# One static plan for the gated attention of both images: projections, keys, values and gates become jobs between the pairs of key tiles

## The chip, the cores and the metric

The kernel runs on one core of a Trainium2 chip. The metric is the time of one execution on the device, in microseconds (us). The core has five engines, each with its own list of instructions, taken in order: TensorE (PE, matrix multiplication), VectorE (DVE), ScalarE (ACT), GpSimd (POOL) and SyncE (SP, which here only issues transfers). They meet through semaphores: an instruction waits until a counter has reached a value, and another engine's instruction raises it.

## What is computed

The model is one block of a vision tower on two images of 64 x 64 tokens with 64 channels (4096 tokens an image): a token embedding, a gated attention, a causal attention and a mixture of experts. The change touches the gated attention alone. With x the normed rows of one image, its reference is

```
uv = silu(xn @ W_uv + b_uv)                 # xn: x scaled to unit mean square, times g
u, v, base = uv[:, :128], uv[:, 128:256], uv[:, 256:]
q = base * gamma[0] + beta[0]
k = base * gamma[1] + beta[1]
attn = square(relu(q @ k.T / sqrt(128)))    # 4096 x 4096, no softmax
out = (u * (attn @ v)) @ W_o + b_o          # added to the block's input h
```

There is no softmax, so the sum over keys needs no maximum and no second pass. After it the mean and the variance of each new row are computed for the next stage's norm.

## The kernel before, in words

Precision is kept near float32 with PE's 32-bit type fp32r by splitting each operand into a rounded part and the rest (hi and lo) and adding three products: hi x hi, hi x lo, lo x hi.

Each image is cut into 8 chunks of 512 tokens. A loop over the two images holds two stages, one behind the other.

*Projection* (a loop over 8 chunks). For each chunk: `split` (DVE, L659 to L664) scales the rows and splits them; `turn` (PE, L453) transposes them; `take_rows` (DVE, L671) copies the result out of PSUM; `project_base_u` (PE, L458) makes base and u, and `project_v` (PE, L471) the values in 8 matmuls of 128 columns; ACT takes Silu of base (L556), u (L558) and v (L563) and copies q and v into their hi parts (L560, L565); DVE makes q (L676), adds the values' bias (L682) and subtracts the rests qlo and Vlo (L689, L692); POOL makes the keys (L603 to L608). The buffers of this stage lie in those of the next: four PSUM banks and the `attn` and `gated` tiles are shared, so the stages can't overlap. At its end POOL adds the output bias `bo` to the image's rows (L612), and DVE's attention waits for that.

*Attention* (a loop over 8 query blocks of 512, each over 16 pairs of key tiles of 128). PE's `scores` (L495 to L497) makes a pair's scores in 6 matmuls of 512 columns; ACT takes relu (L572) and square (L574); DVE's `remainder` rounds them to `attn_hi` (L717) and subtracts `attn_lo` (L721); PE's `weigh_values` (L506, L507 on hi, L510 on lo) adds attn @ v into one PSUM bank in 6 matmuls. The order on PE is weigh(p), scores(p + 3). Scores have two PSUM slots, `attn` and `attn_lo` two buffers, `attn_hi` four. At a block's end DVE's `gate` (L728) multiplies by u, PE's `project_out` (L518) applies W_o, DVE's `add_y` (L734) adds the result to the rows, and POOL computes their mean and variance in 19 small operations (L618 to L631) during the next block.

Of the kernel before, what the change touches and what calls it, by code (L numbers as in the profile page):

```python
# [30 lines left out]
P = 128  # L31
# [3 lines left out]
CH = 512  # L35
# [320 lines left out]

def gated_attention(nc, H, XC, scale, ident, weights):

    PAIRS = BT // 2
    AHEAD = 3
    SLOTS = 4
    LASTQ = CHUNKS - 1
    with ExitStack() as ctx:  # L370
# [5 lines left out]
        warm = m.sb("warm", [P, 1])  # L376
        xn = m.sb("xn", [P, CT, C])
        pair = m.sb("pair", [P, CT, 2 * C])
        qhi = m.sb("qhi", [P, SEQ], F32R)
        qlo = m.sb("qlo", [P, SEQ], F32R)  # L380
        khi = m.sb("khi", [P, SEQ], F32R)
        klo = m.sb("klo", [P, SEQ], F32R)
        Vhi = m.sb("Vhi", [P, BT, GH], F32R)
        Vlo = m.sb("Vlo", [P, BT, GH], F32R)
        uT = m.sb("uT", [P, SEQ])
# [5 lines left out]
        square = m.sb("square", [P, CT, C])  # L391
# [3 lines left out]

        xT = attn_hi[:, 0, 0:CH]
        base, vb = attn[:, 0, 0:CH], attn[:, 0, CH:2 * CH].rearrange("p (t c) -> p t c", c=GH)
        q, k = attn[:, 1, 0:CH], attn[:, 1, CH:2 * CH]
        vs = gated[:].rearrange("p (t c) -> p t c", c=GH)
# [3 lines left out]
        pBase, pU, pV, pT = pS[:, 0, :], pS[:, 1, :], pS[:, 2, :], pS[:, 3, :]  # L403

        split_done = m.sem("split_done")
        pair_made = m.sem("pair_made")
        xT_ready = m.sem("xT_ready")
        xT_made = m.sem("xT_made")
        base_ready = m.sem("base_ready")
        u_ready = m.sem("u_ready")  # L410
        v_ready = m.sem("v_ready")
        vb_made = m.sem("vb_made")
        vs_made = m.sem("vs_made")
        vhi_made = m.sem("vhi_made")
        vlo_made = m.sem("vlo_made")
        base_made = m.sem("base_made")
        u_made = m.sem("u_made")
# [3 lines left out]
        k_made = m.sem("k_made")  # L421
# [11 lines left out]
        pool_chain = m.sem("pool_chain")  # L433

        pe_gate, act_gate, dve_gate, pool_gate = (m.sem(f"{e}_gate") for e in ("pe", "act", "dve", "pool"))
        block = ctx.enter_context(nc.Block())

        @block.tensor
        def _(pe):
            def gated_wait(sem, value):  # L440
                pe.wait_ge(sem, value)
                pe.sem_inc(pe_gate, 1)
# [3 lines left out]
            with pe.Fori(0, BATCH) as b:  # L446
                n0 = b * CHUNKS

                def turn(c):
                    gated_wait(pair_made, n0 + c + 1)  # L450
                    gated_wait(xT_made, n0 + c + 1)
                    for t in range(CT):
                        last = pe.transpose(pT[:, t * P:(t + 1) * P], pair[:, t, :], ident[:])  # L453
# [1701 lines left out]
```

## Time and profile before

| what | us |
|---|---|
| three runs | 2300.85, 2301.51 (median), 2303.61 |
| the profiled execution's own time | 2300.17 |
| its span, first to last instruction | 2298.4 |
| PE busy in the span | 2051.2 (89%) |
| DVE, ACT, POOL busy | 1566.7, 1391.8, 637.7 |
| gated attention, projection of image 0 | 82.7 to 140.4 |
| its attention | 140.4 to 503.4 |
| projection of image 1 | 503.4 to 557.0 |
| its attention | 557 to 920 |
| the last rows' mean and variance on POOL | 920.4 to 929.5 |
| attn_lo on DVE (L721): min, median, max of 256 | 1.215, 1.226, 1.256 |
| function tables loaded by ACT in this stage | 2 of 1.28 each, at 82.70 and 497.33 |

Everything behind 930 (causal attention, routing, experts) is the same in both kernels. The views of the profile name a group by the line, the engine, the operation and the tiles it writes and reads. PEld is PE's loading of the stationary operand, which overlaps the matmuls. PEclk is the share of full speed that the chip granted PE: 1.00 is 2.4 GHz, 0.50 is 1.2 GHz. A matmul's shown duration holds its way through the array; the distance from one start to the next is what it costs in a dense stream.

### The profile page before, as it was taken

Reading aid. Unit: us, or ns where it says so; the run is one execution under the profiler, and the core shown is the slowest. Engines: PE = TensorE matmul, PEld = TensorE weight load, DVE = VectorE, ACT = ScalarE, POOL = GpSimd, SP = SyncE. Lnnn points to the kernel's source line nnn. Section 1 sums busy time; section 2 is a strip of 40 time slices with the busy share of each in tenths; the row PEclk is TensorE's granted clock in tenths of the full one; section 3 lists DMA queues with packets and bytes.
Section 4 is the critical chain, followed back from the end, with each engine's and each line's share of the span. In section 5 each row is a group of like instructions: output and inputs, shape, how many; then the busy total and the mean of one; then the engine's idle time right before and its main releaser. Section 6 shows DMA issues by size and latency. Waiting matters only on the chain. (4 is left out here: it accounts for less than half of the span.)

```text
span 2298.4 us, 34531 instructions
## 1 busy us (share of the span) xinstructions
PE 2051.2 (89%) x10692; PEld 1188.0 (52%) x10692; DVE 1566.7 (68%) x1968; ACT 1391.8 (61%) x2106; POOL 637.7 (28%) x789
## 2 busy tenths in 40 slices
PE   5479999987999999388999999999999998589998
PEld 2368888875888887233333333232233333456655
DVE  4667777766777776578787788776766652676665
ACT  4357777755777776134656666767777676234443
POOL 3222342244222422513222220000000000057775
PEclk9579999987999999589999999999999999589999
DMA  3000000000000000100000000000000000277774
GB/s 85 0 1 0 0 0 0 0 0 0 0 0 0 0 0 0 34 22 11 15 8 15 18 8 9 1 8 8 1 8 8 8 15 1 68 166 180 175 168 102
DMA packets 40652, 65.59 MB, mean 29 GB/s; under 512 B 17091, under 2 KB 28003, under 8 KB 40547
## 3 DMA queue, kind: packets, MB, share of 16 engines
q1 hardware_dynamic: 39827, 64.09, 11.9%
q8 instruction: 62, 1.02, 0.2%
q14 instruction: 43, 0.35, 0.1%
q10 hardware_dynamic: 720, 0.13, 0.0%
HBM read 52.10 MB, written 2.36 MB: 24 GB/s over the span
## 5 line engine op out<-in xcount | busy, mean ns | idle before, releaser
L1424 DVE TENSOR_REDUCE ca.peaks<-ca.pM 128x2 f32<-128x1024 f32 (+3 forms) x576 | 627.7, 1132 | 253.9 <-PE ca.pM L1152 136.0
L1320 ACT ACTIVATE ca.probs<-ca.pS 128x512 f32<-128x512 f32 (+3 forms) x1152 | 591.5, 559 | 273.5 <-PE ca.pS L1171 200.9
L1171 PE MATMUL ca.pS<-ca.QT,ca.KT 99*128 99x512 bf16 (+3 forms) x1152 | 422.2, 372 | 34.9 <-ACT ca.probs L1320 30.8
L1152 PE MATMUL ca.pM<-ca.KT,ca.QT 96*128 96x512 bf16 (+3 forms) x1152 | 382.8, 373 | 30.1 <-DVE ca.peaks L1424 23.2
L572 ACT ACTIVATE ga.attn<-ga.pS 128x1024 f32<-128x1024 f32 x256 | 263.6, 1030 | 156.1 <-PE ga.pS L497 139.2
L721 DVE TENSOR_TENSOR ga.attn_lo<-ga.attn,ga.attn_hi 128x1024 fp32r<-128x1024 f32 x256 | 314.0, 1226 | 35.5
L717 DVE CAST ga.attn_hi<-ga.attn 128x1024 fp32r<-128x1024 f32 x256 | 179.0, 699 | 165.5 <-ACT ga.attn L574 165.5
L1191 PE MATMUL ca.pO<-ca.probs,ca.VA 128*32 128x512 f32 (+3 forms) x2304 | 290.7, 577 | 0.0
L574 ACT ACTIVATE ga.attn<-ga.attn 128x1024 f32<-128x1024 f32 x256 | 271.6, 1061 | 30.1
L1171 PEld LDWEIGHTS ca.pS<-ca.QT,ca.KT 99*128 99x128 bf16 x1152 | 110.6, 98 | 344.0 <-ACT ca.probs L1320 308.4
L1373 POOL TENSOR_TENSOR ca.squares<-all.XC 128x256 f32<-128x256 f32 x16 | 9.8, 613 | 768.7 <-DVE all.XC L1462 768.7
L1884 POOL TENSOR_TENSOR ex.hidden<-ex.part,ex.act 128x512 f32<-128x512 f32 (+1 forms) x128 | 181.8, 1435 | 129.2 <-DVE ex.part L2002 108.0
L495 PE MATMUL ga.pS<-ga.qhi,ga.khi 128*128 (+1 forms) x512 | 201.3, 393 | 13.6 <-DVE ga.Vlo L692 13.6
L506 PE MATMUL ga.pO<-ga.attn_hi,ga.Vhi 128*128 128x512 f32 x512 | 200.8, 392 | 1.4 <-DVE ga.attn_hi L717 1.3
L497 PE MATMUL ga.pS<-ga.qhi,ga.klo 128*128 (+1 forms) x512 | 200.7, 392 | 0.0
L496 PE MATMUL ga.pS<-ga.qlo,ga.khi 128*128 (+1 forms) x512 | 200.6, 392 | 0.0
L507 PE MATMUL ga.pO<-ga.attn_hi,ga.Vlo 128*128 128x512 f32 x512 | 199.3, 389 | 0.0
L1854 ACT ACTIVATE ex.act<-ex.pA 128x512 f32<-128x512 f32 (+1 forms) x176 | 105.3, 599 | 152.5 <-PE ex.pA L1756 148.6
L1152 PEld LDWEIGHTS ca.pM<-ca.KT,ca.QT 96*128 96x128 bf16 x1152 | 110.5, 100 | 143.8 <-issue 51.6
L2002 DVE TENSOR_TENSOR ex.part<-ex.pB,ex.wb 128x512 f32<-128x512 f32 (+1 forms) x176 | 118.8, 687 | 88.0 <-issue 62.5
L510 PE MATMUL ga.pO<-ga.attn_lo,ga.Vhi 128*128 128x512 f32 x512 | 158.2, 390 | 0.8 <-DVE ga.attn_lo L721 0.8
L618 POOL COPY ga.rows<-all.H 128x256 f32 x16 | 13.4, 838 | 476.7 <-DVE all.H L734 476.7
(254 smaller groups left out, 2836.9 us busy)
## 6 DMA issues: line engine op xcount, KB each, us to landing
ex.wb<-wd SPq DMA_DIRECT2D x48, 320.0 KB, 8.9
ex.wb<-wd SPq DMA_DIRECT2D x24, 512.0 KB, 9.0
ex.wb<-wd SPq DMA_DIRECT2D x16, 448.0 KB
ex.wb<-wd SPq DMA_DIRECT2D x40, 128.0 KB
tok.x<-x SPq DMA_DIRECT2D x16, 256.0 KB, 8.4
ca.QT<-ca.QP SPq DMA_DIRECT2D x32, 96.0 KB, 2.3
ca.QT<-ca.QP SPq DMA_DIRECT2D x32, 64.0 KB, 2.1
out<-all.H SPq DMA_DIRECT2D x8, 256.0 KB, 2.8
```

The source lines that it names most:

```text
L495: pe.matmul(out, khi[:, kt], qhi[:, qs], start=True, stop=False)
L496: pe.matmul(out, khi[:, kt], qlo[:, qs], start=False, stop=False)
L497: last = pe.matmul(out, klo[:, kt], qhi[:, qs], start=False, stop=True)
L506: pe.matmul(pO[:], Vhi[:, 2 * p + j, :], hi, start=p == 0 and j == 0, stop=False)
L572: act.activation(attn[:, slot % 2, :], banks, ACT.Relu).then_inc(relu_made, 1)
L574: act.activation(attn[:, slot % 2, :], attn[:, slot % 2, :], ACT.Square).then_inc(squared, 1)
L721: dve.tensor_tensor(attn_lo[:, p % 2, :], attn[:, p % 2, :], attn_hi[:, p % SLOTS, :].bitcast(F32), ALU.subtract).then_inc(lo_made, 1)
L1152: last = pe.matmul(pM[:, h, 0:keys], QT[0:STACK, n % 3, h, t * P:(t + 1) * P], KT[0:STACK, b, h // 2, c * CH:c * CH + keys], start=True, s ...
L1171: last = pe.matmul(pS[:, h % 2, q0:CH], KT[:, b, h // 2, (c * CT + t) * P:(c * CT + t + 1) * P], QT[:, n % 3, h, q0:CH], start=True, stop= ...
L1191: last = pe.matmul(pO[VW * h:VW * h + VW, q0:CH], VA[:, b * BT + c * CT + t, h // 2, :], probs[:, e % 2, h, q0:CH], start=u == 0, stop=u = ...
L1320: act.activation(probs[:, e % 2, hh, q0:CH], pS[:, hh % 2, q0:CH], ACT.Exp, scale=float(HD) ** -0.5).then_inc(probs_made, 1)
L1424: dve.tensor_reduce(peaks[:, t, 2 * k:2 * k + 2, c:c + 1].rearrange("p h c -> p (h c)"), pM[:, 2 * k:2 * k + 2, 0:keys], AX.X, ALU.max).th ...
```

## The change: what it does, and the diff

The two loops become one list made ahead, `gated_plan`. An entry ("tick") g has three parts: the pair to be weighed now (g, counted through both images, 256 in all), the pairs whose scores are to be made ahead (g + 3), and jobs. The opening has three entries without a pair to weigh: they handle the first three chunks of image 0 and the first three score pairs. All other chunks of image 0 are jobs of its first query block; the chunks of image 1 (rows, base and keys) are jobs of image 0's eight blocks, one chunk in each, and its values are jobs of the last of them. Queries and gates are no longer made for a whole image ahead: query n is a job 8 ticks before its block, gate n one in tick 4 of it. The statistics of a block are a job of tick 3 of the next one, the addition of `bo` one of tick 6, and for image 1 of the last block of image 0.

Every engine goes through the same list. In one tick PE does weigh(g), scores(g + 3), and then its part of the jobs (in the first tick of a block the scores come first, and `project_out` of the block before stands behind the weighing). ACT does relu and square of pair g + 3 and then its part of the jobs. DVE does the remainder of pair g + 1 and then its part. POOL has only jobs.

The split of the rows moves from DVE to POOL. The values' bias is added by a matmul of a row of ones instead of by DVE. Jobs have two PSUM banks of their own in turn (`pX`), so `scores` keeps four; `attn_hi` has three buffers instead of four; keys of both images have their own place, queries two buffers of one block, u one. The waits are constants instead of registers, since nothing is a loop.

```diff
+AHEAD = 3
+ALL_PAIRS = BATCH * CHUNKS * PAIRS
+
+
+def pair_of(g):
+
+    block, p = divmod(g, PAIRS)
+    return *divmod(block, CHUNKS), p
+
+
+def gated_plan():
+
+    last = BATCH * CHUNKS
+    jobs = [[] for _ in range(ALL_PAIRS + 1)]
+    opening = [(None, [], [("split", 0), ("split", 1), ("rows", 0), ("base", 0), ("query", 0), ("rows", 1), ("value", 0),
+                           ("split", 2), ("base", 1), ("rows", 2)]),
+               (None, [0, 1], [("value", 1), ("base", 2), ("split", 3)]),
+               (None, [2], [])]
+    for i in range(CHUNKS - 3):
+        jobs[2 * i].append(("rows", i + 3))
+        jobs[2 * i + 1].append(("base", i + 3))
+        if i + 4 < CHUNKS:
+            jobs[2 * i].append(("split", i + 4))
+    for c in range(2, CHUNKS):
+        jobs[2 * c - 3].append(("value", c))
+    jobs[6].append(("add", 0))
+    for c in range(CHUNKS):
+        first = c * PAIRS
+        at = 6 if c else PAIRS - 3
+        jobs[first + at - 2].append(("split", CHUNKS + c))
+        jobs[first + at].append(("rows", CHUNKS + c))
+        jobs[first + at + 2].append(("base", CHUNKS + c))
+        jobs[(CHUNKS - 1) * PAIRS + 2 * c + 3].append(("value", CHUNKS + c))
+    jobs[(CHUNKS - 1) * PAIRS + 1].append(("add", 1))
+    for n in range(last):
+        jobs[n * PAIRS + 4].append(("gate", n))
+        if n:
+            jobs[n * PAIRS - 8].append(("query", n))
+            jobs[n * PAIRS + 3].append(("stats", n - 1))
+    jobs[ALL_PAIRS].append(("stats", last - 1))
+    ticks = [(g if g < ALL_PAIRS else None, [g + AHEAD] if g + AHEAD < ALL_PAIRS else [], jobs[g])
+             for g in range(ALL_PAIRS + 1)]
+    return opening + ticks
...
+    SLOTS = 3
...
+    TURNS = [job for _, _, jobs in PLAN for job in jobs if job[0] in ("rows", "base", "query", "gate", "value")]
+    TURN = {job: i for i, job in enumerate(TURNS)}
+    TAKEN = [sum((other[0] == "rows") == (job[0] == "rows") for other in TURNS[:i + 1]) for i, job in enumerate(TURNS)]
...
+            def turn_rows(n):
+                turn_free(("rows", n))
+                pe.wait_ge(pair_made, ORDER["split"][n] + 1)
+                out = bank(("rows", n))
+                for t in range(CT):
+                    last = pe.transpose(out[:, t * P:(t + 1) * P], pair[:, n % 2, t, :], ident[:])
+                last.then_inc(turn_ready, 1)
+
+            def project(kind, n, col):
+                turn_free((kind, n))
+                wait_taken(pe, TURN["rows", n])
+                pe.wait_ge(split_done, 1)
+                for w in (whi, wlo):
+                    last = pe.matmul(bank((kind, n)), w[:, col:col + GH], xT[:, n % CHUNKS, :], start=w is whi, stop=w is wlo)
+                last.then_inc(turn_ready, 1)
+
+            def project_values(n):
+                turn_free(("value", n))
+                wait_taken(pe, TURN["rows", n])
+                pe.wait_ge(split_done, 1)
+                pe.wait_ge(bias_made, 1)
+                out = bank(("value", n))
+                pe.matmul(out.rearrange("p (t c) -> p t c", c=GH), ones[:], bcast(bvrow[:], 1, CT), start=True, stop=False,
+                          skip_group_check=True)
...
+            for now, ahead, jobs in PLAN:
+                opens = now is not None and now and now % PAIRS == 0
+                if now is None or opens:
+                    for g in ahead:
+                        scores(g)
+                if now is not None:
+                    weigh_values(now)
+                    if opens:
+                        project_out(now // PAIRS - 1)
+                    else:
+                        for g in ahead:
+                            scores(g)
+                elif jobs and jobs[0][0] == "stats":
+                    project_out(BLOCKS_ALL - 1)
+                for kind, n in jobs:
+                    if kind == "rows":
+                        turn_rows(n)
+                    elif kind in ("base", "query"):
+                        project(kind, n, 2 * GH)
+                    elif kind == "gate":
+                        project(kind, n, 0)
+                    elif kind == "value":
+                        project_values(n)
...
+            def take_query(n):
+                wait_ready(act, ("query", n))
+                if n:
+                    act.wait_ge(qlo_made, n)
+                act.activation(q[:], bank(("query", n)), ACT.Silu, bias=bcol[:, 2:3]).then_inc(taken_by_act, 1)
+                act.wait_ge(q_made, n + 1)
+                if n >= 2:
+                    act.wait_ge(scores_ready, (n - 1) * PAIRS)
+                act.activation(qhi[:, n % 2, :], q[:], ACT.Copy).then_inc(qhi_made, 1)
+
+            def take_gate(n):
+                wait_ready(act, ("gate", n))
+                if n:
+                    act.wait_ge(gated_made, n)
+                act.activation(u[:], bank(("gate", n)), ACT.Silu, bias=bcol[:, 0:1]).then_inc(taken_by_act, 1)
+
+            def take_values(n):
+                b, c = divmod(n, CHUNKS)
+                wait_ready(act, ("value", n))
+                i = ORDER["value"][n]
+                if i:
+                    act.wait_ge(vlo_made, i)
+                act.activation(vs[:].rearrange("p t c -> p (t c)"), bank(("value", n)), ACT.Silu).then_inc(taken_by_act, 1)
+                wait_taken(act, TURN["value", n])
+                if b:
+                    act.wait_ge(pairs_summed, (CHUNKS - 1) * PAIRS + 2 * c + 2)
+                act.activation(Vhi[:, c * CT:(c + 1) * CT, :], vs[:], ACT.Copy).then_inc(vhi_made, 1)
...
+            for now, ahead, jobs in PLAN:
+                for g in ahead:
+                    relu_square(g)
+                for kind, n in jobs:
+                    if kind == "base":
+                        take_base(n)
...
+            def split(n):
+                i = ORDER["split"][n]
+                if i:
+                    pool.wait_ge(pair_made, i)
+                pool.tensor_tensor(xn[:], XC[:, tiles_of(n), :], bcast(scale[:, tiles_of(n)], 2, C), ALU.mult).then_inc(xn_made, 1)
+                if i >= 2:
+                    wait_ready(pool, ("rows", n - 2))
+                pool.wait_ge(xn_made, i + 1)
+                pool.tensor_copy(pair[:, n % 2, :, 0:C].bitcast(F32R), xn[:]).then_inc(xhi_made, 1)
+                pool.wait_ge(xhi_made, i + 1)
+                pool.tensor_tensor(pair[:, n % 2, :, C:2 * C], xn[:], pair[:, n % 2, :, 0:C],
+                                   ALU.subtract).then_inc(pair_made, 1)
+
+            def make_keys(n):
+                b, c = divmod(n, CHUNKS)
+                i = ORDER["base"][n]
+                own = slice(c * CH, (c + 1) * CH)
+                wait_taken(pool, TURN["base", n])
+                pool.tensor_scalar(base[:], base[:], gb[:, 1:2], gb[:, 3:4], ALU.mult, ALU.add).then_inc(k_affine, 1)
+                pool.wait_ge(k_affine, i + 1)
+                pool.tensor_copy(khi[:, b, own], base[:]).then_inc(khi_made, 1)
+                pool.wait_ge(khi_made, i + 1)
+                pool.tensor_tensor(klo[:, b, own], base[:], khi[:, b, own].bitcast(F32), ALU.subtract).then_inc(k_made, 1)
...
+            def take_rows(n):
+                wait_ready(dve, ("rows", n))
+                if n >= CHUNKS:
+                    for kind in ("value", "query", "gate"):
+                        wait_ready(dve, (kind, n - CHUNKS))
+                dve.tensor_copy(xT[:, n % CHUNKS, :], bank(("rows", n))).then_inc(taken_by_dve, 1)
+
+            def make_query(n):
+                own = q[:]
+                wait_taken(dve, TURN["query", n])
+                dve.tensor_scalar(own, own, gb[:, 0:1], gb[:, 2:3], ALU.mult, ALU.add).then_inc(q_made, 1)
+                dve.wait_ge(qhi_made, n + 1)
+                dve.tensor_tensor(qlo[:, n % 2, :], own, qhi[:, n % 2, :].bitcast(F32), ALU.subtract).then_inc(qlo_made, 1)
+
+            def value_rest(n):
+                c = n % CHUNKS
+                own = slice(c * CT, (c + 1) * CT)
+                dve.wait_ge(vhi_made, ORDER["value"][n] + 1)
+                dve.tensor_tensor(Vlo[:, own, :], vs[:], Vhi[:, own, :].bitcast(F32), ALU.subtract).then_inc(vlo_made, 1)
+
+            def remainder(g):
+                dve.wait_ge(squared, g + 1)
+                if g >= SLOTS:
+                    dve.wait_ge(pairs_summed, g - SLOTS + 1)
+                dve.tensor_copy(attn_hi[:, g % SLOTS, :], attn[:, g % 2, :]).then_inc(hi_made, 1)
+                if g and g % PAIRS == 0:
+                    gate(g // PAIRS - 1)
+                if g >= 2:
+                    dve.wait_ge(pairs_summed, g - 1)
+                dve.wait_ge(hi_made, g + 1)
+                dve.tensor_tensor(attn_lo[:, g % 2, :], attn[:, g % 2, :], attn_hi[:, g % SLOTS, :].bitcast(F32),
+                                  ALU.subtract).then_inc(lo_made, 1)
...
+            for now, ahead, jobs in PLAN:
+                if now is None and ahead and ahead[-1] == AHEAD - 1:
+                    remainder(0)
+                elif now is not None:
+                    if now + 1 < ALL_PAIRS:
+                        remainder(now + 1)
                     else:
-                        remainder(qb + 1, 0, lambda: gate(qb))
-                        remainder(qb + 1, 1)
-                    add_y(qb)
-
-                gated_wait(bo_added, b + 1)
-                remainder(0, 0)
-                remainder(0, 1)
-                with dve.Fori(0, LASTQ) as qb:
-                    query_block(qb, False)
-                query_block(LASTQ, True)
+                        gate(BLOCKS_ALL - 1)
+                    if now and now % PAIRS == 1:
+                        if now > PAIRS:
+                            add_y(now // PAIRS - 1)
+                elif jobs and jobs[0][0] == "stats":
+                    add_y(BLOCKS_ALL - 1)
+                for kind, n in jobs:
+                    if kind == "rows":
+                        take_rows(n)
+                    elif kind == "query":
+                        make_query(n)
+                    elif kind == "value":
+                        value_rest(n)
 
 
 def normed_input(nc, XC, scale, next_weights):
```

## Rows read from the trace of the kernel before

**Rows 1.** Windows by stage: busy us of each engine, then granted clock.
```profile
82.70:140.40 57.70, 34.27 (x129) 28.71 (x129) 39.84 (x66) 26.85 (x42) 28.05 (x25) 0.56 0.00 0
140.40:503.40 363.00, 360.06 (x1600) 295.94 (x1600) 253.69 (x272) 269.02 (x258) 99.79 (x133) 0.99 0.00 0
503.40:557.00 53.60, 32.40 (x128) 26.77 (x129) 37.79 (x64) 25.37 (x40) 32.30 (x44) 0.63 0.00 0
```

**Rows 2.** Timeline of one steady pair: start, us, engine, line, operation [idle before <- releaser].
```profile
182.50 0.39 PE L497 MATMUL ga.pS<-ga.qhi,ga.klo 128*128 x1
...
183.09 1.03 ACT L572 ACTIVATE ga.attn<-ga.pS 128x1024 f32<-128x1024 f32 x1 [0.52 <-PE ga.pS L497]
...
184.24 1.06 ACT L574 ACTIVATE ga.attn<-ga.attn 128x1024 f32<-128x1024 f32 x1
...
185.56 0.69 DVE L717 CAST ga.attn_hi<-ga.attn 128x1024 fp32r<-128x1024 f32 x1 [0.66 <-ACT ga.attn L574]
...
186.40 1.23 DVE L721 TENSOR_TENSOR ga.attn_lo<-ga.attn,ga.attn_hi 128x1024 fp32r<-128x1024 f32 x1
...
188.17 0.39 PE L506 MATMUL ga.pO<-ga.attn_hi,ga.Vhi 128*128 128x512 f32 x1
```

**Rows 3.** Waits, 140 to 920 us: us in total, times, longest.
```profile
ACT ga.attn L572 <- DVE ga.attn_lo L721: 16.7, 16, 1.1
DVE ga.gated L728 <- PE ga.pO L510: 15.5, 16, 1.0
```

**Rows 4.** Timeline of the first image's projection, first chunks.
```profile
86.17 1.09 PE L453 MATMUL ga.pS<-all.ident,ga.pair 128*128 128x128 f32 x4 [21.32 <-DVE ga.pair L664]
...
87.51 0.69 DVE L671 CAST ga.attn_hi<-ga.pS 128x512 fp32r<-128x512 f32 x1 [1.68 <-PE ga.pS L453]
...
90.08 0.69 ACT L556 ACTIVATE ga.attn<-ga.pS,gw.cols 128x512 f32<-128x512 f32 x1 [5.88 <-PE ga.pS L458]
...
91.03 0.55 DVE L676 TENSOR_SCALAR ga.attn<-ga.attn,gw.cols 128x512 f32<-128x512 f32 x1 [1.71 <-ACT ga.attn L556]
...
95.58 0.63 ACT L565 ACTIVATE ga.Vhi<-ga.gated 128x512 f32 x1 [0.21 <-ACT ga.gated L563]
...
96.48 0.69 DVE L692 TENSOR_TENSOR ga.Vlo<-ga.gated,ga.Vhi 128x512 f32 x1 [0.15 <-issue]
```

**Rows 5.** Timeline, PE alone, end of the second projection, high clock.
```profile
550.78 0.28 PE L471 MATMUL ga.pS<-ga.whi,ga.attn_hi 128*128 128x128 f32 x1
550.89 0.27 PE L471 MATMUL ga.pS<-ga.wlo,ga.attn_hi 128*128 128x128 f32 x1
```

**Rows 6.** Timeline, POOL alone: statistics of two neighbouring blocks, first and last operations.
```profile
417.27 0.89 POOL L618 COPY ga.rows<-all.H 128x256 f32 x1 [27.09 <-DVE all.H L734]
...
434.42 0.34 POOL L631 COPY all.scale<-ga.mean 128x4 f32 x1 [0.24 <-POOL ga.mean L629]
...
461.85 0.89 POOL L618 COPY ga.rows<-all.H 128x256 f32 x1 [27.08 <-DVE all.H L734]
```

**Rows 7.** Timeline at the end of the first projection.
```profile
134.81 4.49 POOL L612 TENSOR_TENSOR all.H<-all.H,gw.bo 128x2048 f32 x1
134.93 4.92 DVE L692 TENSOR_TENSOR ga.Vlo<-ga.gated,ga.Vhi 128x512 fp32r<-128x512 f32 x1 [1.21 <-ACT ga.Vhi L565]
```

**Rows 8.** Timeline of PE: first scores of image 0, fourth pair's end, image 1.
```profile
140.40 0.77 PE L495 MATMUL ga.pS<-ga.qhi,ga.khi 128*128 128x512 f32 x1 [8.22 <-DVE ga.Vlo L692]
...
144.77 0.39 PE L496 MATMUL ga.pS<-ga.qlo,ga.khi 128*128 128x512 f32 x1
...
149.86 0.39 PE L497 MATMUL ga.pS<-ga.qhi,ga.klo 128*128 x1
...
557.01 0.77 PE L495 MATMUL ga.pS<-ga.qhi,ga.khi 128*128 128x512 f32 x1 [5.39 <-DVE ga.Vlo L692]
```

**Rows 9.** Windows of 0.5 us at the end of image 0's attention.
```profile
500.00:500.50 0.50, 0.48 (x2) 0.05 (x1) 0.00 (x0) 0.00 (x0) 0.00 (x0) 1.00 0.00 0
...
503.00:503.50 0.50, 0.00 (x0) 0.00 (x0) 0.39 (x1) 0.00 (x0) 0.00 (x0) 0.63 0.00 0
```

More of the change, by code:

```diff
@@ new lines, in scores @@
+            def scores(g):
+                b, qb, p = pair_of(g)
+                n = b * CHUNKS + qb
+                if p == 0:
+                    pe.wait_ge(qlo_made, n + 1)
+                if qb == 0 and p % 2 == 0:
+                    pe.wait_ge(k_made, ORDER["base"][b * CHUNKS + p // 2] + 1)
+                if g >= 2:
+                    pe.wait_ge(relu_made, g - 1)
+                for j in range(2):
+                    keys = slice((2 * p + j) * P, (2 * p + j + 1) * P)
+                    out = pS[:, 2 * (g % 2) + j, :]
+                    pe.matmul(out, khi[:, b, keys], qhi[:, n % 2, :], start=True, stop=False)
+                    pe.matmul(out, khi[:, b, keys], qlo[:, n % 2, :], start=False, stop=False)
+                    last = pe.matmul(out, klo[:, b, keys], qhi[:, n % 2, :], start=False, stop=True)
+                last.then_inc(scores_ready, 1)
@@ new lines, in weigh_values @@
+            def weigh_values(g):
+                b, qb, p = pair_of(g)
+                n = b * CHUNKS + qb
+                if p == 0 and n:
+                    pe.wait_ge(gated_made, n)
+                if qb == 0 and p % 2 == 0:
+                    pe.wait_ge(vlo_made, ORDER["value"][b * CHUNKS + p // 2] + 1)
+                pe.wait_ge(hi_made, g + 1)
+                for j in range(2):
+                    hi = attn_hi[:, g % SLOTS, j * CH:(j + 1) * CH]
+                    pe.matmul(pO[:], Vhi[:, 2 * p + j, :], hi, start=p == 0 and j == 0, stop=False)
+                    pe.matmul(pO[:], Vlo[:, 2 * p + j, :], hi, start=False, stop=False)
+                pe.wait_ge(lo_made, g + 1)
+                for j in range(2):
+                    last = pe.matmul(pO[:], Vhi[:, 2 * p + j, :], attn_lo[:, g % 2, j * CH:(j + 1) * CH],
+                                     start=False, stop=p == PAIRS - 1 and j == 1)
+                last.then_inc(pairs_summed, 1)
@@ new lines, in project_out @@
+            def project_out(n):
+                pe.wait_ge(gated_made, n + 1)
+                if n:
+                    pe.wait_ge(h_made, n)
+                for t in range(CT):
+                    last = pe.matmul(pY[:, t * C:(t + 1) * C], gated[:, t * P:(t + 1) * P], wo[:], start=True, stop=True)
+                last.then_inc(y_ready, 1)
+            for now, ahead, jobs in PLAN:
[21 more added lines that the diff above has]
+                        project_values(n)
```

391 lines of the change are left out of this document (124 added, 267 removed).

## The prediction

> **What bounds the kernel now.** I read the stretches by stage first [rows 1]. The reader is to see two kinds of stretch. In attention (140.4 to 503.4 us, and again from 557) TensorE (PE) is busy 360 of 363 us at a granted clock of 0.99. In the two projections (82.7 to 140.4 and 503.4 to 557) it is busy 60% at 0.56 to 0.63, and no engine is full: each waits for the next one's result. So PE's stream bounds attention, and a chain over four engines bounds the projections. Then I read one steady pair of key tiles [rows 2], because the change puts new work between pairs, and then the waits [rows 3].
>
> The steady pair gives the timetable on which the rest stands. Call zero the moment when PE has issued the last score matmul of a pair (182.50 + 0.23 = 182.73; from 182.50 to 188.17 are 25 matmuls, 0.227 each, so a pair of 12 is 2.72). Relu starts at +0.36, square ends at +2.57, DVE's attn_hi runs from +2.83 to +3.52, attn_lo from +3.67 to +4.90. PE wants attn_hi at +5.44 (188.17) and attn_lo four matmuls later, at +6.35. The slack is 1.9 us for attn_hi and 1.3 for attn_lo (0.15 from DVE to PE). ACT never runs ahead: relu starts right behind the scores. Whatever holds DVE for over 2 us between two pairs therefore stops PE. The waits show such a hold: the gate waits for PE up to 1.0 us, 16 times, and ACT then waits up to 1.1 us for attn_lo behind it [rows 3]; that is short enough for PE not to stop.
>
> **The change part by part.**
>
> *Opening.* The first image now needs three chunks, not eight, before its first pair. The same steps, with their distances from the first image's projection [rows 4]: the block starts at 82.7; POOL splits chunk 0 (three operations on 256 elements; its copy of that size takes at most 0.89 beside a busy DVE [rows 6]; I take 2.1 in all) to 85.1; four cold transposes 1.09; DVE's copy ends at 87.3; ACT's first Silu starts 1.88 behind it, 89.2. Query and keys of chunk 0 are done at about 93.5, chunk 1's rows are taken at 94.6, its base and chunk 2's rows leave PE at 96.8. Two score pairs, ten matmuls of them at the low clock, end at 101.2; value 1, base 2 and the third pair at 104.1. ACT, in order, has relu and square of two pairs, then Silu and copy of value 1, by 105.8; DVE subtracts the value rest and only then makes attn_hi of pair 0, 107.4. The fourth score pair ends at about 110.7, against 150.1 now [rows 8]. Gain 39, bounds 30 and 44.
>
> *Between the images.* Scores of the second image start 416.6 us behind those of the first [rows 8]. Eight blocks are 8 x 44.58 = 356.6 (block to block, the statistics' first copy [rows 6]). The other 60.0 (drain, projection, refill) go: gain 60.
>
> *PE's jobs inside attention.* Transposes cost 0.11 each at the high clock (half of L453's cold 0.22), projections of 512 columns 0.227 per matmul, value matmuls of 128 columns 0.11 [rows 5]. 13 chunks of rows x 0.44, 13 bases x 0.45, 14 values x (8 x 0.11 + 0.23 for the bias), 15 queries and 16 gates x 0.45: 5.7 + 5.9 + 15.5 + 14.0 = 41. PE is full there, so all of it is on the path.
>
> Without new waits that would be -39 - 60 + 41 = -58. But the jobs have waits, and each engine takes its list in order.
>
> *Queries.* In tick T, ACT does relu and square of pair T+3 and then the job; DVE does its remainder of pair T+1 and then the job. So make_query stands in front of remainder(T+2), and waits for ACT, which is a pair and a half further on. With zero as above for pair T+3: ACT is free at 2.57, Silu to 3.3 (0.69); DVE's affine, 0.25 later, 3.6 to 4.1; ACT's copy 4.3 to 4.95 (0.63); DVE's qlo 5.15 to 5.85 (0.69, as Vlo) [rows 4]; then attn_hi of T+2, 5.9 to 6.6 instead of 0.1 to 0.8, and attn_lo to 7.95. PE wants that attn_hi at 0.45 + 2.72 = 3.17 and gets it at 6.75: 3.6 us. It wants attn_lo at 7.65 and gets it at 8.1: 0.45. Lost: 4.0 us, and nothing is left over for the pairs after. With a base in the same tick ACT has one Silu more and POOL's key operations stand beside DVE's: 4.5. Queries 9 to 15 cost 7 x 4.0 = 28, queries 2 to 8 cost 7 x 4.5 = 31.
>
> *Values.* The same place, shorter: Silu to 3.3, copy 3.5 to 4.15, Vlo to 5.0, attn_hi of T+2 to 5.75, PE wants it at 1.1 + 2.72 = 3.8 and gets it at 5.9; with attn_lo 2.6 us. Eight in the last block of image 0: 21.
>
> *First block.* Bases and values share the odd ticks, rows the even ones. The first such tick loses 2.4, the next ones 3.1 (ACT's relu then waits for attn_lo), query 1 in between 4.6, the last value 2.6; POOL's addition of the bias holds DVE once (below), about 3. Together 25.
>
> *Rows of image 1.* Alone they are covered: the transposes are done at 0.6, DVE's copy ends at 1.4, attn_hi of T+2 at 2.1, wanted at 3.2. But POOL now does the split, behind the statistics of the block before: these take 17.5 us beside a busy DVE (417.27 to 434.76 [rows 6]) and start about 6.4 after the third score pair of the block; the rows of tick 6 are wanted at 20.5 on that count, statistics and split end at about 24.2. PE waits 3.7 us, in blocks 1 to 6 (in block 7 the values have slowed PE enough): 22.
>
> *Addition of the bias.* It leaves the path before each image, where it held DVE's last subtraction for 4.92 us instead of 0.69 [rows 7, 4] and PE with it (inside the 39 and 60 above), and lies beside attention, where it can hold a remainder once: 4.5 less the slack, 2 for the second one.
>
> *POOL's other new operations.* The long addition held DVE [rows 7]; beside the short statistics DVE's attn_lo was hardly longer (the table of the profile: 1.226 us median, 1.256 at most). I take 0. If each of 26 splits and key makings (2 to 3 us) held DVE for half its length, it would be 30 before slack: the upper bound. The Trainium skill speaks for that bound (SBUF — State Buffer, Who interferes with whom): VectorE and GpSimd share a port pair, whichever starts first keeps it for the whole instruction, and a DVE operation with two SBUF inputs or in its two-port mode is blocked meanwhile. By that rule alone the sum would be up to 30 higher; the trace agrees for the addition and not, so far, for the statistics.
>
> *Clock.* PE now has pauses of 3.6 us. After the first image the dense matmuls end at 500.5, eight small ones follow at 501.6, and at 503.0 the granted clock falls [rows 9]; from rest, ten score matmuls from 140.40 to 144.77 took 0.437 each instead of 0.227 [rows 8]: 2.1 us a fall. The pauses of the queries and the rows are 21 and each as long as that stretch; I count half of them as falls, 22, with 0 and 70 (values too) as bounds.
>
> *Other edits.* The bias of the values as a matmul row, the unrolled loops, and SLOTS = 3: nothing. The matmul spacing is the same in code with fixed addresses, and weigh(T-1), for which attn_hi of T+2 waits, is done long before. ACT keeps 0.5 us a pair free, so a lone gate or base delays nothing.
>
> Waits: 28 + 31 + 21 + 25 + 22 + 2 = 129. Sum: -58 + 129 + 22 = +93 on the profiled execution's 2300.17 (span 2298.4 and 1.8 around it): 2393; the median of the runs lies 1.3 above it: 2394.
>
> **Rivals.**
>
> *The handshakes are covered.* If DVE and ACT met in a job without holding the next remainder, only the -58 would stay: 2242. The point of decision is 58 us over 29 queries and values: below 2.0 us each the kernel is faster. For it: DVE and ACT are idle over a quarter of attention [rows 1]. Against: idle time is not order, and the gate's wait does hold what stands behind it [rows 3]. With waits of half my size: 2300 - 58 + 65 + 11 = 2318, still slower.
>
> *The clock falls in every pause*, those of the values too, 33 in all: 2372 + 70 = 2442. For it: the fall at 503.0 after a weaker pause. Against: the clock stayed up through the gaps of 0.4 to 1.1 us at 497 to 500.
>
> *It doesn't fall at all*: 2372 (2300 + 71, and 1.3).
>
> *POOL becomes the bound of the first block*: 5 more chunks x (split and keys, 5 us alone, 10 stretched as the statistics are) = 50 against the 5 x 10.5 that I give these ticks. It is even now; each 10% more costs 5 us: 2400 and above.
>
> **How the numbers follow.** Slower through held remainders, with few or some falls of the clock, 2355 to 2420: 0.58. Every pause a fall, or POOL too: 0.13 (2420 to 2445). Waits of half the size, 2308 to 2355: 0.13. Covered, faster: 0.12. Within 0.2% (4.6 us, about what a measurement of this kernel can tell from no change): 0.04. So faster 0.12, same 0.04, slower 0.84. The likeliest is 2394, its own range 2355 to 2420; the range to hold 8 in 10 is 2325 to 2440.
>
> **What would show it.** Right: in the waits, PE's value matmuls wait for attn_hi, in some 30 places, 2 to 4 us each; DVE waits for ACT's Silu and copy in make_query and value_rest; PE waits for pair in blocks 1 to 6; the first weighing is near 107, the gated stage ends near 1015 instead of 920; the clock in attention is below 0.95. Wrong: PE busy over 97% between 110 and the end of the stage, or queries without a pause in front of the weighing two ticks on; then the order of the lists doesn't hold what I say it holds. If the pauses are there and the total is still lower, the gain of the opening or of the seam was mis-sized.

## The result, and the profile after

The changed kernel takes 2354.9 us (median; before 2301.9 beside it): ratio 1.0227, 95% interval 1.0204 to 1.0251, slower by 53 us. The forecast was 2394, range 2325 to 2440. The profiled execution took 2352.42 (span 2350.6).

The median lies on the border between what the forecast called likeliest (2355 to 2420) and its case of waits of half the size (2308 to 2355): 53 us more than before, where it had 92.

The opening first. Timeline of PE, changed kernel: first weighing, last matmul of the fourth score pair, next job.

```profile
105.78 0.47 PE L560 MATMUL ga.pO<-ga.attn_hi,ga.Vhi 128*128 128x512 f32 x1 [1.44 <-DVE ga.attn_hi L777]
...
109.12 0.39 PE L547 MATMUL ga.pS<-ga.qhi,ga.klo 128*128 128x512 f32 x1
112.56 0.63 PE L508 MATMUL ga.pX<-all.ident,ga.pair 128*128 128x128 f32 x4 [3.05 <-POOL ga.pair L677]
```

The fourth pair is issued at 109.3, against 150.1 [rows 8]: 40.7 earlier. All of it is gone at the end of the first block, whose rows DVE adds at 199.52, before at 193.66 (that block holds jobs now, too).

The waits that answer to [rows 3], 112 to 977.8 us: total, times, longest.

```profile
ACT ga.attn L645 <- DVE ga.attn_lo L783: 122.9, 48, 8.0
...
DVE ga.q L763 <- ACT ga.q L616: 58.9, 15, 4.2
PE ga.pO L560 <- DVE ga.attn_hi L777: 57.6, 28, 7.6
DVE ga.Vlo L771 <- ACT ga.Vhi L638: 53.4, 14, 5.1
...
PE ga.pX L508 <- POOL ga.pair L677: 9.2, 7, 3.0
```

A remainder is held when DVE stands in front of it and waits for something else. DVE waits for ACT in 15 queries and 14 values; PE waits behind that for attn_hi, and ACT for attn_lo: the hold runs in a circle. Windows that answer to [rows 1]: two blocks of image 0, the block with the values of image 1, one block of image 1. Columns: busy us of PE, PEld, DVE, ACT, POOL, then granted clock.

```profile
199.50:253.20 53.70, 48.28 (x212) 39.37 (x211) 35.27 (x39) 35.79 (x37) 18.83 (x27) 0.97 0.00 1
412.10:464.60 52.50, 48.44 (x212) 39.49 (x211) 34.25 (x39) 35.70 (x37) 17.02 (x25) 0.97 0.00 1
521.90:593.70 71.80, 65.06 (x281) 47.38 (x279) 38.95 (x46) 43.16 (x51) 14.67 (x25) 0.95 0.00 1
695.30:743.60 48.30, 46.03 (x206) 37.54 (x205) 32.74 (x38) 35.07 (x36) 12.50 (x19) 1.00 0.00 1
```

PE, busy 360 of 363 us before, stands still for 2 to 7 us of each block. One query of image 1, which answers to [rows 2] (zero is 764.36 + 0.23 = 764.59):

```profile
764.36 0.40 PE L547 MATMUL ga.pS<-ga.qhi,ga.klo 128*128 128x512 f32 x1
...
764.79 1.02 ACT L645 ACTIVATE ga.attn<-ga.pS 128x1024 f32<-128x1024 f32 x1 [0.60 <-PE ga.pS L547]
...
765.85 1.06 ACT L647 ACTIVATE ga.attn<-ga.attn 128x1024 f32<-128x1024 f32 x1
...
766.81 0.67 ACT L616 ACTIVATE ga.q<-ga.pX,gw.cols 128x512 f32<-128x512 f32 x1
...
767.52 0.55 DVE L763 TENSOR_SCALAR ga.q<-ga.q,gw.cols 128x512 f32<-128x512 f32 x1 [4.00 <-ACT ga.q L616]
...
768.10 0.63 ACT L620 ACTIVATE ga.qhi<-ga.q 128x512 fp32r<-128x512 f32 x1 [0.61 <-DVE ga.q L763]
768.76 0.69 DVE L765 TENSOR_TENSOR ga.qlo<-ga.q,ga.qhi 128x512 fp32r<-128x512 f32 x1 [0.69 <-ACT ga.qhi L620]
769.37 0.69 DVE L777 CAST ga.attn_hi<-ga.attn 128x1024 fp32r<-128x1024 f32 x1
...
770.11 0.50 PE L560 MATMUL ga.pO<-ga.attn_hi,ga.Vhi 128*128 128x512 f32 x1 [2.14 <-DVE ga.attn_hi L777]
```

This is the chain of the prediction, step by step and in its order, from ACT's Silu at +2.22 to PE's weighing at +5.52, where I had some 2.6 and 6.75. Each operation has the duration that I took, within 0.05; the steps between them are shorter.

By stage (starts of DVE's additions of a block's rows, L734 before, L797 after): the last is at 919.60 before and 977.36 after, +57.8. The next stage begins 55.5 later (990.82 against 935.34 for its first POOL operation): POOL's last statistics are 2.3 shorter. At the end of the span it is 52.3. The 3.2 between arise in stages that the change doesn't touch. In the eleven versions with the static plan the stretch from the last addition to the end of the span takes 1371.6 to 1376.4 us though its code is the same, so 3.2 is no more than it varies by; the cause is open.

### The profile page after: what moved, and what is told of

It is laid out like the page before. It is cut to its first block and busy times, and to the rows that moved or that the text cites. A ratio compares the mean times of both kernels' runs of the same rounds, so it can differ in the third digit from the quotient of the medians.

```text
span 2350.6 us, 30094 instructions
## 1 busy us (share of the span) xinstructions
PE 2077.3 (88%) x10740; PEld 1187.2 (51%) x10740; DVE 1557.7 (66%) x1911; ACT 1392.7 (59%) x2120; POOL 646.7 (28%) x837
## 5 line engine op out<-in xcount | busy, mean ns | idle before, releaser
L783 DVE TENSOR_TENSOR ga.attn_lo<-ga.attn,ga.attn_hi 128x1024 fp32r<-128x1024 f32 x256 | 321.9, 1257 | 26.0 <-DVE ga.attn_hi L777 1.4
L777 DVE CAST ga.attn_hi<-ga.attn 128x1024 fp32r<-128x1024 f32 x256 | 192.8, 753 | 114.5 <-ACT ga.attn L647 110.3
L560 PE MATMUL ga.pO<-ga.attn_hi,ga.Vhi 128*128 128x512 f32 x512 | 210.8, 412 | 59.2 <-DVE ga.attn_hi L777 59.1
L545 PE MATMUL ga.pS<-ga.qhi,ga.khi 128*128 128x512 f32 x512 | 205.5, 401 | 0.0
L546 PE MATMUL ga.pS<-ga.qlo,ga.khi 128*128 128x512 f32 x512 | 204.6, 400 | 0.0
L561 PE MATMUL ga.pO<-ga.attn_hi,ga.Vlo 128*128 128x512 f32 x512 | 204.4, 399 | 0.0
L547 PE MATMUL ga.pS<-ga.qhi,ga.klo 128*128 128x512 f32 x512 | 204.0, 398 | 0.0
L564 PE MATMUL ga.pO<-ga.attn_lo,ga.Vhi 128*128 128x512 f32 x512 | 165.7, 406 | 4.8 <-DVE ga.attn_lo L783 2.6
L560 PEld LDWEIGHTS ga.pO<-ga.attn_hi,ga.Vhi 128*128 128x128 f32 x512 | 98.9, 193 | 89.8 <-DVE ga.attn_hi L777 66.1
```

Of the source, the lines that this page charges most:

```text
L545: pe.matmul(out, khi[:, b, keys], qhi[:, n % 2, :], start=True, stop=False)
L546: pe.matmul(out, khi[:, b, keys], qlo[:, n % 2, :], start=False, stop=False)
L560: pe.matmul(pO[:], Vhi[:, 2 * p + j, :], hi, start=p == 0 and j == 0, stop=False)
L561: pe.matmul(pO[:], Vlo[:, 2 * p + j, :], hi, start=False, stop=False)
L783: dve.tensor_tensor(attn_lo[:, g % 2, :], attn[:, g % 2, :], attn_hi[:, g % SLOTS, :].bitcast(F32), ALU.subtract).then_inc(lo_made, 1)
```

## Experiments

My theory: PE's pauses come from the order of the lists. DVE's part of a job stands in front of the next remainder and waits for ACT, which is a pair and a half further on. The rival is load: ACT, POOL and PE have more to do, and the work costs its time wherever it stands. The table has, from each profiled execution, the starts of the additions and the distances between them (blocks of image 0 without POOL's long addition; the one with it; the one with the values of image 1; blocks of image 1 without its first, which still has one value, and its last):

| kernel | median us | first block's rows | image 0 | with addition | with values | image 1 | last rows |
|---|---|---|---|---|---|---|---|
| before | 2301-2302 | 193.66 | 44.55-44.60 | - | - | 44.57-44.60 | 919.60 |
| changed | 2354.9 | 199.52 | 52.46-53.67 | 57.36 | 71.76 | 48.28-49.91 | 977.36 |
| e1 queries later | 2289.0 | 197.28 | 47.32-48.75 | 53.23 | 67.56 | 45.44 | 915.42 |
| e2 values later | 2321.1 | 182.73 | 52.44-55.23 | 57.33 | 59.88 | 48.29-49.92 | 948.24 |
| e3 bias in pieces | 2348.9 | 196.14 | 52.76-55.62 | 53.45 | 72.28 | 48.28-49.93 | 974.30 |
| e4 all later | 2247.4 | 176.21 | 46.70-46.81 | 46.77 | 57.42 | 45.44 | 872.51 |
| e5 and split earlier | 2240.2 | 169.49 | 46.72-46.78 | 46.77 | 57.42 | 45.44 | 865.86 |
| e6 opening whole, in e4 | 2258.3 | 186.50 | 46.73-46.76 | 46.77 | 57.42 | 45.44 | 882.81 |
| e7 opening whole, in changed | 2345.1 | 192.82 | 52.41-56.54 | 57.92 | 71.76 | 48.28-49.89 | 974.58 |
| e8 filled pauses | 2341.5 | 200.09 | 51.33-52.70 | 57.44 | 71.76 | 48.30 | 966.61 |
| e9 seam whole, in e5 | 2273.3 | 172.34 | 45.44-45.47 | 45.44 | 94.96 | 45.44 | 897.03 |
| e10 keys late | 2345.5 | 201.10 | 50.39-54.87 | 56.18 | 70.96 | 48.28-49.90 | 970.41 |

**e1, queries later.**

```diff
             jobs[n * PAIRS - 8].append(("query", n))
+            for later, part in ((2, "q_affine"), (3, "q_hi"), (4, "q_lo")):
+                jobs[n * PAIRS - 8 + later].append((part, n))
```

> The query's steps are parted: ACT's Silu stays where it is, DVE's affine step comes two ticks later, ACT's copy three, DVE's qlo four (the scores want it five ticks later). Theory (order): DVE's two steps stand in front of the next remainder and wait for ACT, which is a pair and a half further on; nothing else makes the pauses. Then the pauses in front of the weighing go in all 15 places, with the low-clock stretch behind them: blocks of image 1 fall from 48.3-49.9 to 45.6, blocks of image 0 from 52.5-53.5 to 47.1 (44.58 + 1.8 of PE's jobs + 0.7 for the rows), 70 us in all, 2285. Rival (load): ACT has only half a microsecond a pair free and POOL's key steps hold DVE, so the work costs PE time wherever it stands: at most a third comes back, 2330 or more.

2289.0, ratio to before 0.9942 (0.9922 to 0.9962). From block 1 on no query has a pause; the blocks of image 1 fall to 45.44. Behind the first block PE waited 45.0 us for attn_hi in the changed kernel (199 to 978 us, 21 times, 7.6 at most); the same line in e1, 197 to 916:

```profile
PE ga.pO L563 <- DVE ga.attn_hi L786: 4.3, 7, 1.0
```

Moving three small operations down their lists is worth 62 us at the end of the stage, and by itself makes it 12 us faster than the kernel before. The work is the same, so it was the order and not the load.

**e2, values later.**

```diff
+        jobs[(CHUNKS - 1) * PAIRS + 2 * c + 4].insert(0, ("v_lo", CHUNKS + c))
```

(Vlo was made in tick + 3; the chunks of image 0 likewise, one tick later.)

> Vlo of a value chunk is made one tick later, behind the remainder that it now precedes. Theory (order): the 8.55 us from value to value in the last block of image 0 become two pairs and PE's job, 5.44 + 1.46 = 6.9, so 12 us there, and about as much for the six values of the first block (gaps of 1.4 to 1.9 and what follows them): 24 in all, 2331. Rival (load): ACT has two more operations in the tick, and relu is late whatever DVE does: under 8 us, 2347 or more.

2321.1, 1.0086 (1.0059 to 1.0113): 34 us off, 29 of them at the end of the stage, 12 in the block with the values as expected, 17 in the first block, where I had 12; block 1 gives 1.6 back.

**e3, the bias in pieces.**

```diff
-    jobs[6].append(("add", 0))
-    jobs[(CHUNKS - 1) * PAIRS + 1].append(("add", 1))
+        jobs[n * PAIRS + 10].append(("add", n))
```

(`add` now adds one chunk.)

> POOL adds the output bias to the rows in 16 additions of one chunk, one a block, instead of two of one image. Theory (shared port): the addition of one image held DVE's attn_hi for 4.9 us; an addition of an eighth, some 0.6 us, lies within DVE's slack. Block 6 falls from 57.4 to 52.5, and the first block by about 3: 8 us, 2347. Rival: the hold comes from the number of places where POOL and DVE meet, not their length: 16 holds cost as much as two, 2355.

2348.9, 1.0209 (1.0190 to 1.0228): 6 us less by the medians, whose intervals overlap, and 3.1 by the last rows; I had 8. The block with the addition loses 3.9, the first block 3.4. But the pauses behind the queries grow from 3.26 to 3.79 beside image 0: the pieces stand two ticks behind a query in POOL's list, right behind the keys, and meet what the query holds up: DVE's attn_hi there takes 1.21 instead of 0.69. Length counts, and place too.

**e4, all three, and splits, rows and bases two ticks later** (`at = 8 if c else PAIRS - 3`).

> The three edits together (query later, value later, bias in pieces), and the rows and bases of image 1 two ticks later in their block, behind POOL's statistics. Theory (order): the gains add up, 70 + 24 + 8 + 4 = 106, to 2249: the time without waits, with PE over 97% busy from the first weighing to the end of the stage. Rival (load): what is taken out of one place turns up in the next, 2300 or more, and no version of this plan beats the kernel before, 2302.

2247.4, 0.9762 (0.9744 to 0.9780). The gains add up, and a little more. By the last rows the three alone give 61.9 + 29.1 + 3.1 = 94.1 us, all together 104.9; of the 10.7 more, 6 are PE's waits for `pair` in blocks 1 to 6, which the later rows take away, and 3 the longer pauses that e3 alone had made. (By the medians: 65.9 + 33.8 + 6.0, and 107.5 together.) One pause of 4.1 us is left, at 110.9, for POOL's split.

**e5, that split earlier.**

```diff
-("split", 2), ("base", 1), ("rows", 2)]),
-               (None, [0, 1], [("value", 1), ("base", 2), ("split", 3)]),
+("split", 2), ("base", 1), ("split", 3), ("rows", 2)]),
+               (None, [0, 1], [("value", 1), ("base", 2)]),
```

> The kernel with queries, values, bias and rows moved (2247), and POOL's split of chunk 3 ahead of the keys of chunk 2, not behind them. In it PE waits 4.1 us for pair at 110.9, and the matmuls behind that are at the low clock. Theory: POOL's list holds the split behind keys that wait for ACT, which has two pairs first; ahead of them it is done in time. Pause and fall go, 4 to 6 us: 2242. Rival: POOL has no time for it at all there (split and keys of three chunks), the wait moves to the keys of chunk 2: 2247.

2240.2, 0.9735 (0.9712 to 0.9758): this version beats both kernels. Windows of it: blocks of image 0, the one with the values, one of image 1.

```profile
169.50:216.30 46.80, 46.80 (x212) 38.36 (x211) 35.68 (x39) 35.69 (x37) 23.57 (x28) 1.00 0.00 1
403.20:450.00 46.80, 46.80 (x212) 38.32 (x211) 35.22 (x39) 35.59 (x37) 19.34 (x26) 1.00 0.00 1
450.00:507.40 57.40, 57.40 (x276) 45.58 (x275) 38.74 (x45) 43.40 (x51) 18.75 (x26) 1.00 0.00 1
645.10:690.50 45.40, 45.40 (x206) 37.65 (x205) 32.60 (x37) 34.95 (x36) 13.32 (x20) 1.00 0.00 1
```

PE never stops and the clock is 1.00, with all of the change's work still in the blocks. That is the rival of covered handshakes, reached: 2240 where the prediction gave it 2242. So close a hit is partly luck: the last rows stand 53.7 earlier than before, where the prediction had 58; the last statistics are 2.3 shorter, and the other 4.8 come from the stretch behind, whose code is the same.

**e6 and e7, the opening whole.** All eight chunks of image 0 ahead of its first pair, in e4 (e6) and in the changed kernel (e7). The lines of e7; in e6 the query's and the values' parts follow them in the list:

```diff
+    whole = [("split", 0), ("split", 1), ("rows", 0)]
+    for c in range(CHUNKS):
+        whole += [("base", c)] + ([("query", 0)] if c == 0 else [])
+        whole += [("rows", c + 1)] if c + 1 < CHUNKS else []
+        whole += [("value", c)]
+        whole += [("split", c + 2)] if c + 2 < CHUNKS else []
+    opening = [(None, [], whole), (None, [0, 1], []), (None, [2], [])]
```

> The kernel with queries, values, bias and rows moved (2247), but with all eight chunks of image 0 projected ahead of its first pair, as in the kernel before; image 1 stays interleaved. Theory (order): with the held remainders gone the early start is worth its 41 us less PE's jobs (14) and what the first block still waits for. In the kernel before the first block's rows are added at 193.7, here at 176.2; without the bias ahead of the pairs (-4) and with gate, query, rows and base in the block (+1.8) that is 15 us lost: 2262. Rival: the first block is bound by POOL, and interleaving its projections gains nothing: 2247.

> The changed kernel itself, its waits left as they are, with all eight chunks of image 0 projected ahead of its first pair. Theory (order): the 41 us of earlier start are all given back inside the first block, in PE's jobs (14) and held remainders: the changed kernel adds the first block's rows at 199.5, the kernel before at 193.7, and this one should at 193.7 - 4 (bias) + 1.8 (jobs) + 4.5 (query 1) + 3 (bias once, inside) = 199: 2355, the same as the changed kernel. Rival: the early start is worth 41 - 14 = 27 net whatever the waits, 2382.

e6 took 2258.3 (0.9802, 0.9784 to 0.9821), 11 more than e4; its first rows are added at 186.50 instead of 176.21. With everything ahead the place of POOL's split no longer matters, so e6 compares with e5 as well: 17.0 later in its first rows, 18 us in all. e7 took 2345.1 (1.0179, 1.0161 to 1.0197), 10 less than the changed kernel; its first rows are added at 192.82 instead of 199.52, its last only 2.8 earlier. So the early start is worth 10 us in e4, where PE still waits for the split, and 17 in e5; with held remainders it is worth nothing, or less.

**e8, the pauses filled.** Their results are not used (`FILL` is 16):

```diff
+                if (g + 6) % PAIRS == 0 and g < ALL_PAIRS - PAIRS:
+                    for _ in range(FILL):
+                        pe.matmul(pY[:, CT * C:2 * CT * C], khi[:, 0, 0:P], khi[:, 0, 0:CT * C], start=True, stop=True)
                 pe.wait_ge(hi_made, g + 1)
```

> The changed kernel with 16 more matmuls of 256 columns (0.11 each, 1.8 us, results not used) on PE in front of each of the 15 weighings that wait behind a query. They fit into the pauses (2.1 to 3.3 us), so the pauses' ends stay where they are. Theory (clock): the 5 to 12 matmuls at half speed behind the pauses come from PE's rest in them; with less rest they go, 1.7 us in each of the seven pauses beside image 0 and 1.6 in three of image 1: 17 us, 2338, and the blocks' granted clock is 1.00. Rival: the clock falls for another reason (a count of seldom falls), the added matmuls gain nothing: 2355 or above.

2341.5, 1.0163 (1.0145 to 1.0181): 13 less, 11 of them at the end of the stage. Timelines of PE behind the pause of block 3, first the changed kernel, then e8:

```profile
335.65 0.67 PE L560 MATMUL ga.pO<-ga.attn_hi,ga.Vhi 128*128 128x512 f32 x1 [3.26 <-DVE ga.attn_hi L777]
...
336.12 0.63 PE L561 MATMUL ga.pO<-ga.attn_hi,ga.Vlo 128*128 128x512 f32 x1
...
336.55 0.63 PE L560 MATMUL ga.pO<-ga.attn_hi,ga.Vhi 128*128 128x512 f32 x1
```

```profile
330.28 2.07 PE L560 MATMUL ga.pY<-ga.khi 128*128 128x256 f32 x16
333.73 0.50 PE L564 MATMUL ga.pO<-ga.attn_hi,ga.Vhi 128*128 128x512 f32 x1 [1.38 <-DVE ga.attn_hi L781]
334.07 0.39 PE L565 MATMUL ga.pO<-ga.attn_hi,ga.Vlo 128*128 128x512 f32 x1
334.30 0.40 PE L564 MATMUL ga.pO<-ga.attn_hi,ga.Vhi 128*128 128x512 f32 x1
```

Behind the unfilled pause matmuls start 0.43 apart (granted clock 0.52 from 335.7 to 339.1, the lower level); behind the filled one 0.23 (1.00 from 333.7 to 337.1).

**e9, the seam whole.** In e5, rows and bases of seven chunks of image 1 in one list four ticks ahead of its first weighing, its values in one list just ahead of it:

```diff
+    for c in range(1, CHUNKS):
+        jobs[seam - 4] += [("rows", CHUNKS + c), ("base", CHUNKS + c)]
+        jobs[seam - 4] += [("split", CHUNKS + c + 2)] if c + 2 < CHUNKS else []
+    for c in range(CHUNKS):
+        jobs[seam - 1] += [("value", CHUNKS + c), ("v_lo", CHUNKS + c)]
```

> The best kernel so far (2240), but of image 1 seven chunks' rows and bases stand in one list, ahead of the scores of its first pair, and its eight values in one list ahead of its first weighing, as in the kernel before; only its first chunk's rows, base and query stay among the pairs of image 0. Theory (order): jobs in a row wait for each other over four engines, some 5 us a chunk for rows and base and 2.5 us a value, 55 in all; between pairs they cost PE's own 18.5. So 37 us are lost: 2277; the interleaving across the seam is worth that. Rival: three pairs of scores and weighings beside the lists keep PE busy, and little is lost, 2255.

2273.3, 0.9869 (0.9841 to 0.9898): 33 us more than e5, 31.2 by the last rows. Of these 2.9 arise in the opening, which the edit leaves as it was; the block with the seam is 37.5 longer, the six before it 1.3 shorter each and the one behind it 1.4. So interleaving across the seam earns 28 us, and the early opening 17 in the same kernel (e6 against e5).

**e10, keys late.**

```diff
                 wait_taken(pool, TURN["base", n])
+                if n > CHUNKS:
+                    pool.wait_ge(lo_made, c * PAIRS + 8 + 4)
```

> The changed kernel with one added wait: POOL makes the keys of image 1's chunks 1 to 7 only when DVE has done the remainder that the query of the same tick holds up. ACT's second Silu in that tick stays. Theory (shared port): the pauses behind the queries are 3.26 us beside image 0 and 2.14 beside image 1 because DVE's qlo took 1.67 instead of 0.69 beside POOL's klo. Without it the pause is 2.3, and the low clock behind it comes in under half of the places: 7 x 1.0 + 4 x 1.7 = 14, 2341. Rival (ACT's second Silu makes the difference): the pauses stay at 3.26, 2355.

2345.5, 1.0187 (1.0160 to 1.0214): 9 of the 14, 7.0 by the last rows. Timeline of the query of block 3, changed kernel, and then the seven qlo in the groups by line (195 to 560 us; busy, mean ns), changed kernel and e10:

```profile
333.19 1.26 POOL L689 TENSOR_TENSOR ga.klo<-ga.base,ga.khi 128x512 fp32r<-128x512 f32 x1
333.33 1.67 DVE L765 TENSOR_TENSOR ga.qlo<-ga.q,ga.qhi 128x512 fp32r<-128x512 f32 x1 [0.69 <-ACT ga.qhi L620]
334.92 0.68 DVE L777 CAST ga.attn_hi<-ga.attn 128x1024 fp32r<-128x1024 f32 x1
```

```profile
L765 DVE TENSOR_TENSOR ga.qlo<-ga.q,ga.qhi 128x512 fp32r<-128x512 f32 x7 | 11.7, 1664 | 4.9 <-ACT ga.qhi L620 4.9
```

```profile
L767 DVE TENSOR_TENSOR ga.qlo<-ga.q,ga.qhi 128x512 fp32r<-128x512 f32 x7 | 4.8, 692 | 4.9 <-ACT ga.qhi L620 4.9
```

The qlo is back at 0.69 and the pause at 2.29, with ACT's second Silu still in the tick: the difference was POOL's. The clock still falls in ten places behind 200 us, as in the changed kernel, where I expected fewer, and the first two blocks are 1.6 and 1.2 longer; that is the missing part.

## Why the prediction was right, and where its sizes were off

The direction and the mechanism were right: held remainders, and the two places where they arise (e1, e2). The prediction's waits and clock came to 151; by e5 (865.86 against 977.36) they are 111.5: the first block 30.0, the five with a query and rows 31.3, the one with the addition 10.6, the one with the values 14.3, image 1 25.2. Step by step:

- *Opening* 39: 40.7. *Between the images* less *PE's jobs*: without waits the forecast was -58; the last rows of e5 stand 53.7 earlier than before, so PE's jobs were some 6 us too small. A value takes PE 1.46 (its last score matmul to the first weighing, less one spacing: 545.79, 547.48) instead of 1.11; of that the matmul that adds the bias takes 0.43 (in e5, 471.50 to 471.93), where I had 0.23. Rows, base, query and gate of a block take 2.2 (46.77 less 44.57) instead of 1.8.
- *Queries* 4.0 without a base: 2.84 (48.28 less 45.44). Each of five steps from engine to engine was 0.1 to 0.2 shorter than the rows of the kernel before, whose waits in loops count with registers; POOL's 19 statistics operations, the same in both kernels, show such a difference alone: mostly 0.18 from one's end to the next one's start before (417.27 to 434.76), 0.08 now (306.57 to 320.48). That the registers make it is argued, not shown. *Queries* 4.5 with a base: 5.1 (52.46 less 47.34), of which e8 gives 1.1 to the clock.
- *Values* 21 in the last block: 11.9 (e2), 1.5 a value instead of 2.6. In front of attn_hi PE stands only 0.4 to 0.7 us; the rest is in smaller gaps, as in front of attn_lo. That the shorter steps and PE's longer job make this is argued, not shown.
- *First block* 25: 30 with the low clock (199.52 less 169.49 in e5).
- *Rows of image 1* 22: this was furthest off. PE waited 2.2 in one block and 0.8 in five, 6 us. I took the statistics' 17.5 from [rows 6]; they now take 13.9, split and all 15.9 (of the 3.6 less, 1.9 are the shorter steps above):

```profile
306.57 0.79 POOL L703 COPY ga.rows<-all.H 128x256 f32<-128x256 f32 x1 [25.03 <-DVE all.H L797]
...
320.29 0.19 POOL L716 COPY all.scale<-ga.mean 128x4 f32<-128x4 f32 x1
320.56 0.61 POOL L671 TENSOR_TENSOR ga.xn<-all.XC,all.scale 128x256 f32<-128x256 f32 x1
...
321.79 0.72 POOL L677 TENSOR_TENSOR ga.pair<-ga.xn,ga.pair 128x256 f32<-128x256 f32 x1
```

- *Clock* 22: 11 (e8). The number of falls was about right: ten behind the first block, where I counted half of 21. It fell behind all five pauses of 3.26 us, the addition's (7.55) and query 8's (2.59), and three of the seven of 2.1 to 2.2. The price was not: in e8 eight blocks are 1.0 to 2.2 shorter, 1.4 on average, where I had 2.1 a fall.
- *Addition of the bias* 2: 3.9 (e3), or 4.9 against the blocks without it. The hold fell onto a remainder that a query already held, so there was no slack to hide it, and PE stood for 7.55 us, the longest pause; answers to [rows 7]:

```profile
492.90 4.94 POOL L730 TENSOR_TENSOR all.H<-all.H,gw.bo 128x2048 f32<-128x2048 f32 x1
493.42 4.98 DVE L777 CAST ga.attn_hi<-ga.attn 128x1024 fp32r<-128x1024 f32 x1
...
498.45 0.80 PE L560 MATMUL ga.pO<-ga.attn_hi,ga.Vhi 128*128 128x512 f32 x1 [7.55 <-DVE ga.attn_hi L777]
```

- *POOL's other operations* 0, with 30 as bound: 7 to 9 (e10). The rule of the Trainium skill that I set against my zero (SBUF — State Buffer, Who interferes with whom) was the better guide: DVE's qlo ended at 335.00, 0.55 behind the end of POOL's klo, which had started 0.14 before it. In the changed kernel all 48 remainders and qlo from 100 us on that start with more than 0.2 us of a POOL operation left take longer by what is left of it, less 0.14 to 0.16 us: qlo at 333.33 with 1.12 left 0.98, attn_hi at 493.42 with 4.42 left 4.29, attn_lo at 124.12 with 0.37 left 0.22. My evidence was blind to that: of the 256 attn_lo of the kernel before none started with more than 0.18 us of a POOL operation left. Its second projection had the case that mattered, a qlo beside klo that took 1.44 instead of 0.68, and I overlooked it:

```profile
549.33 1.29 POOL L608 TENSOR_TENSOR ga.klo<-ga.attn,ga.khi 128x512 f32 x1 [0.17 <-POOL ga.khi L606]
549.73 1.44 DVE L689 TENSOR_TENSOR ga.qlo<-ga.attn,ga.qhi 128x512 fp32r<-128x512 f32 x1
```

Of the signs named, PE's waits for attn_hi were there (28, mean 2.1), those for `pair` too, and the first weighing stands at 105.78 against 107; but the stage ended near 980 and not 1015, and the clock in attention was 0.97 from 105.8 to 977.4, not below 0.95. My last sentence there was wrong: the pauses are there and the total is lower, yet the opening was sized well, and the opening, the seam and PE's jobs together were off by 4. It was the waits that were too large, by their handoffs, and some errors cancelled: POOL's hold on DVE, the bias and the first block were too small. That the time still lies within the range owes something to these.

## What to carry to other kernels

When jobs are put between the steps of a pipeline in which each engine runs at its own lead, place each engine's part by that engine's lead: what waits for another engine goes behind the work that the bottleneck wants next, one to four steps later if the deadline allows. A plan that looks bad can be one reordering away from good: here 53 us slower became 61 us faster with no work taken out; two long additions were cut in eighths and the rest is order. Price a wait with the handoffs of the code as it will be, and look for every long operation whose length shows up in the engine that is late, here POOL's in DVE's; an average over places where the two hardly meet does not show it.

## What the runs showed that I had not expected

The hold goes both ways: in e10 POOL's klo took 2.14 us instead of 1.26 in block 3, where it met DVE's remainders; in the other six places it took 1.29 to 1.62. And matmuls whose results nobody uses, 16 in each of 15 pauses, made the kernel 13 us faster (11 by the last rows), since PE then stayed at its higher level behind them.
